# A decoder block with split-float products: where the operands of its float32r matmuls lie within 512 bytes of a partition

## What was changed

The constant `GAP` is gone, the rows of `dp_hi`, `dp_lo`, `x2_hi` and `x2_lo` follow each other closely, and three tensors that nothing reads or writes are allocated ahead of `gu_hi` (192 bytes), `dp_hi` (320 bytes) and `x2_hi` (800 bytes). With them every stationary operand of the two large float32r products starts at 416 by 512 bytes and every moving one at 352. No instruction is added, removed or moved on any engine. Writes into `dp_hi`, `dp_lo`, `x2_hi` and `x2_lo` keep their element counts.

```diff
@@ -44,7 +44,6 @@
 TWO_PI = 6.2831850
 HALF_PI = 1.57079625
-GAP = 12
 
@@ -149,11 +148,13 @@
         gu_raw = sb("gu_raw", [P, DC, GUW])
+        sb("before_gu", [P, 48])
         gu_hi, gu_lo = sb("gu_hi", [P, DC, 2, EH], F32R), sb("gu_lo", [P, DC, 2, EH], F32R)
 
         router_w = sb("router_w", [P, DC, 2 * E], F32R)
         dp_raw = sb("dp_raw", [P, HC, D])
-        dp_hi, dp_lo = [sb(n, [P, HC, D + GAP], F32R)[:, :, 0:D] for n in ("dp_hi", "dp_lo")]
+        sb("before_dp", [P, 80])
+        dp_hi, dp_lo = sb("dp_hi", [P, HC, D], F32R), sb("dp_lo", [P, HC, D], F32R)
@@ -193,7 +194,8 @@
 
-        x2_hi, x2_lo = [sb(n, [P, 2, DC, S + GAP], F32R)[:, :, :, 0:S] for n in ("x2_hi", "x2_lo")]
+        sb("before_x2", [P, 200])
+        x2_hi, x2_lo = sb("x2_hi", [P, 2, DC, S], F32R), sb("x2_lo", [P, 2, DC, S], F32R)
```

## The computation

```python
x = _layernorm(x + ssm(x))                       # diagonal state space, 32 complex states
x = _layernorm(x + smooth_quant_expert(x, ...))  # int8-like products, one expert per sequence
# the last block, h = x as [1024, 256], E = 8, H = 176
logits = h @ router_w.T
vals, idx = lax.top_k(softmax(logits), 2)        # normed to shares: combine [T, E]
for e in range(E):
    gate, up = split(h @ gate_up_proj[e].T, 2)
    out += combine[:, e] * ((silu(gate) * up) @ down_proj[e].T)
x = _layernorm(x + out)
```

## The kernel as it stood

| operand | before | after |
|---|---|---|
| `gu_hi`, `gu_lo` (stationary, every block) | 224 | 416 |
| `hid_hi`, `hid_lo` (stationary, every block) | 64 | 416 |
| `x2_hi` (moving): sequences 0 and 2, c = 0, 1 | 128, 176 | 352, 352 |
| `x2_hi` (moving): sequences 1 and 3, c = 0, 1 | 224, 272 | 352, 352 |
| `x2_lo` (moving): sequences 0 and 2, c = 0, 1 | 320, 368 | 352, 352 |
| `x2_lo` (moving): sequences 1 and 3, c = 0, 1 | 416, 464 | 352, 352 |
| `dp_hi` (moving), row block h = 0 to 10 | 352 + 48 h | 352 |
| `dp_lo` (moving), row block h = 0 to 10 | 384 + 48 h | 352 |
| `router_w` (moving, c = 0) | 224 | 416 |
| `ident`, `ones` (float32 transposes and fillers) | 416 | 352 |

### One profiled run, no edit

The page is one execution under the profiler, slowest core; times in us unless marked ns, Lnnn a source line. Parts: engine busy times, 40 slices in busy tenths (PEclk is TensorE's granted clock), DMA queues, the critical chain, the costliest instruction groups (busy, mean ns, idle before and its releaser), DMA issues.

```text
span 159.3 us, 3398 instructions
## 1 busy us (share of the span) xinstructions
PE 145.5 (91%) x1158; PEld 139.3 (87%) x1158; DVE 111.0 (70%) x384; ACT 86.2 (54%) x187; POOL 81.3 (51%) x132
## 2 busy tenths in 40 slices
PE   6598768987799999999999999999999999999980
PEld 6487657876699998999999999999999999999970
DVE  3998968989888979699738697857834842353342
ACT  6441498489965787536557776364554403335210
POOL 5623399587967369531139654224836023427321
PEclk9959978999999999999999999999999999999998
DMA  3999990000000363000344001025520024510001
GB/s 104 268 375 413 362 334 31 0 0 2 4 0 4 105 146 114 1 4 2 89 154 153 6 0 37 2 56 152 162 66 0 0 65 142 159 35 6 33 0 66
DMA packets 13313, 14.55 MB, mean 91 GB/s; under 512 B 1744, under 2 KB 13040, under 8 KB 13040
## 3 DMA queue, kind: packets, MB, share of 16 engines
q1 hardware_dynamic: 13296, 14.34, 28.4%
HBM read 13.25 MB, written 1.08 MB: 90 GB/s over the span
## 4 chain that ended last, share of the span: by engine, by line
PE 74%; DMA 8%; DVE 6%; ACT 4%; SPq 3%; issue 2%; POOL 1%; POOLq 0%; ACTq 0%
PE ps_gu L365 13%; PE ps_gu L366 13%; PE ps_gu L370 13%; DMA gu_raw<-in_guT 8%; PE ps_out L386 6%; PE ps_out L387 6%; PE ps_out L390 6%; PE ps_ab L399 1%; ACT gu_hi L804 1%; PE ps_ab L404 1%; PE ps_ab L515 1%; SPq L269 1%; PE ps_tr L336 1%; PE ps_tr L335 1%; PE ps_s L399 1%
## 5 line engine op out<-in xcount | busy, mean ns | idle before, releaser
L365 PE MATMUL ps_gu<-x_hi,gu_hi 128*128 128x256 f32 x176 | 46.5, 286 | 0.1
L366 PE MATMUL ps_gu<-x_hi,gu_lo 128*128 128x256 f32 x176 | 45.5, 281 | 0.0
L1216 POOL TENSOR_TENSOR gu_raw<-gu_raw 128x512 f32<-128x512 f32 (+1 forms) x24 | 28.4, 1195 | 21.9 <-DVE gu_raw L1605 14.0
L370 PE MATMUL ps_gu<-x_lo,gu_hi 128*128 128x256 f32 x176 | 35.1, 281 | 0.0
L365 PEld LDWEIGHTS ps_gu<-x_hi,gu_hi 128*128 128x128 f32 x176 | 33.2, 189 | 0.3 <-ACT x_hi L930 0.3
L366 PEld LDWEIGHTS ps_gu<-x_hi,gu_lo 128*128 128x128 f32 x176 | 33.2, 189 | 0.0
L370 PEld LDWEIGHTS ps_gu<-x_lo,gu_hi 128*128 128x128 f32 x176 | 27.0, 188 | 0.0
L1611 DVE TENSOR_TENSOR hid_lo<-gu_raw,hid_hi 128x512 fp32r<-128x512 f32 (+1 forms) x24 | 15.3, 652 | 13.9 <-ACT hid_hi L840 13.9
L840 ACT ACTIVATE hid_hi<-gu_raw 128x512 fp32r<-128x512 f32 (+1 forms) x24 | 14.3, 595 | 14.1 <-POOL gu_raw L1216 13.8
L386 PE MATMUL ps_out<-dp_hi,hid_hi 128*128 128x256 f32 x77 | 20.7, 289 | 0.0
L387 PE MATMUL ps_out<-dp_lo,hid_hi 128*128 128x256 f32 x77 | 20.1, 281 | 0.0
(11 more groups left out here) (271 smaller groups left out, 306.0 us busy)
## 6 DMA issues: line engine op xcount, KB each, us to landing
gu_raw<-in_guT SPq DMA_DIRECT2D x1, 2824.0 KB, 12.2
gu_raw<-share_rows SPq DMA_DIRECT2D x16, 128.0 KB, 3.3
dp_raw<-in_dpT SPq DMA_DIRECT2D x1, 1408.0 KB, 15.6
u_feat<-in_xT SPq DMA_DIRECT2D x4, 256.0 KB, 4.2
w_feat<-in_wT SPq DMA_DIRECT2D x4, 256.0 KB, 9.7
out<-u_feat SPq DMA_DIRECT2D x8, 128.0 KB, 1.8
gu_raw<-share_rows SPq DMA_DIRECT2D x8, 112.0 KB, 3.0
gu_raw<-share_rows SPq DMA_DIRECT2D x8, 96.0 KB, 2.9
```

What stands on the lines that cost most here:

```text
L365: pe.matmul(dst, gu_hi[:, c, kind, col], x2_hi[:, b % 2, c], start=(c == 0), stop=False)
L366: pe.matmul(dst, gu_lo[:, c, kind, col], x2_hi[:, b % 2, c], start=False, stop=False)
L370: last = pe.matmul(dst, gu_hi[:, c, kind, col], x2_lo[:, b % 2, c], start=False, stop=(c == DC - 1))
L1216: pool.tensor_tensor(hid[:, lo:hi], hid[:, lo:hi], shares[:, lo:hi], ALU.mult).then_inc(hid_ready, 1)
```

## Timing with the edit

Change in run time: -1.2%.

| | before | changed |
|---|---|---|
| median, us (18 runs each) | 161.13 | 159.24 |
| lowest, highest | 159.26, 162.1 | 157.6, 161.17 |
| ratio to before, 95% interval | | 0.9879 (0.9845 to 0.9912) |

The account below looks back on a forecast made before the run. PE's distances between matmul starts were taken to bound the kernel from about 42 us. Only the float32r matmuls' term was nonzero: median 160.53 - 0.55 = 160.0 us, with an 8 in 10 range of 156.9 to 162.7.

Parts of the forecast that it names:

- What bounds the kernel: From about 42 us to the last float32r matmul at 154.50 us, time is a sum of distances between matmul starts.
- The relation counts: In gate_up and down, the moving operand's address against the next stationary one's can change a loss of 5.5 to 8 ns.
- Part 3: The 792 float32r matmuls of gate_up and down: mean distance from 118.2 to 117.5 ns, -0.55 us.
- first rival: Gate_up and down matmuls settle in a beat avoiding collisions, 112 to 115.5 ns; 157.3 us with waits handed back; chance 0.36.
- Parts 1, 2 and 5: Unchanged instructions, ACT, POOL and DVE writers of the moving operands, and transposes reading `ident`: each zero.
- Part 4: First float32r matmul after float32 or bfloat16 ones keeps about 0.20 us to the next start; number of switches unchanged.
- The slack: Expert chain on DVE, POOL and ACT: with PE 4 us ahead, at most some tenths handed back to waits.
- What would show it: Groups of six starts in gate_up equal in sequences 1 and 2, about 705 ns; down's groups the same length.
- The bad beat: Gate_up and down matmuls meet the collision every time, 120 to 122 ns; 162.7 us at 121; chance 0.26.
- No effect: Addresses don't matter to gate_up and down; sequences differ from something else PE meets; 160.5 us; chance 0.10.

Follow-up runs that it names:

- without pads: Uniform rows as in the changed kernel but without its three unread tensors, against the kernel before: ratio 1.0101 (1.003 to 1.0172).
- first profile: First profiled execution of the changed kernel, no further edit: 161.17 us, left out of the ratio as a slow execution.
- the two comparisons: The changed kernel measured twice against the kernel before, no further edit the second time: ratios 0.9879 and 0.9923.
- second profile: Another profiled execution of the same changed kernel, no edit: 158.98 us, span 157.2.

## Looking back

### Why the prediction was right, point by point

**What bounds the kernel** held: from 42 us on the time is the sum of distances between starts. The table above is the test of it, since eleven layouts that differ only in where tensors lie move the time as their distances say.

**The relation counts** held and is now shown: a shift of everything by 32 bytes changes nothing, a shift of the moving operands against the stationary ones by 192 bytes costs 2.0% (1.0123 against 0.9923, compared side by side) between two kernels with equally uniform rows. The reading of the earlier trace rows as an effect of addresses, and against the other engines, was right: over whole sequences gate_up has 119.5, 117.7, 118.8 and 117.8 ns in the kernel before, in turn as the places of `x2` are, and 120.0, 119.8, 119.8 and 119.6 without pads, where all sequences have the same places.

**Part 3, the float32r matmuls**, is the term that was mis-sized. I took 118.2 ns for the present mean and 117.5 for the new one, -0.55 us. Measured are 118.4 before and 115.8 (first profile) or 116.1 (second) after: 792 x 2.3 to 2.6 ns = 1.8 to 2.1 us, against 1.9 us measured. The 117.5 was no beat at all but a value picked between three regular stretches. What the changed kernel does is between my forecast and the first rival: some two fifths of the matmuls (43% of the threes in the first profile, 36% in the second) run in the good beat, at 113.3 where I had priced 113.8, the others at 117.7, a little below the mean before. I had the mechanism of this rival (one relation lets a beat settle) but let it decide for all matmuls or none. That the same program holds two stable beats was nowhere in my cases.

**The number** came nearer than the working deserved. The forecast of 160.0 started from a median of 160.53 in three runs, and 18 runs of the same kernel gave 161.13. From there a gain of 0.55 us would have been 160.6, 1.3 us above the 159.24 measured; the low start hid 0.6 us of this. The wide range held the result since it took in both beats, and not by the 117.5 ns; the narrower one, 159 to 161.5, held 159.24 only by the low start. Over 1% faster had 0.36 and within 1% had 0.38, and the two comparisons, 1.2% and 0.8%, fall on either side of that line.

**Parts 1, 2 and 5** (instructions, writers, transposes) at zero held; ACT, DVE and POOL are busy for 85.7, 110.7 and 81.2 us against 86.2, 111.0 and 81.3 in the earlier trace rows. **Part 4** held too; the sequence of formats is as it was. **The slack** held, but not wholly: the second profile has no wait of PE behind 42 us; the first has one of 0.3 us for the expert chain (`hid_hi`, at 151 us), within the tenths that I had allowed, and the one of 1.3 us for the quantised weights, which I had not looked for.

**What would show it.** The groups of six are not equal between the sequences, as I had written they should be if addresses set the distance. Taken by the letter this would have refuted the mechanism. They are equal to one of two values instead, 680 and 707 ns, in each stretch, and gate_up and down share them. The test was too narrow for a kernel with two stable beats. What should have stayed did: the router's matmuls of the second profile are 111 to 112 ns apart, and from the last matmul's end to the end of the last DVE instruction of the earlier trace rows it takes 2.5 us in both kernels.

**The rivals.** The bad beat exists, at 120.0 ns, but at relations 0 and 256 bytes and not at 64. No effect is refuted. The router's matmuls, with 16 or 8 moving columns, are 111 ns apart; those with loads of the same size and 256 moving columns take 113.3 to 120 ns, by how the two addresses stand to each other. The Trainium skill, in TensorE: Matmul & The Clock Gate, under Step-by-step: what each phase is for, says that loading the next weights takes no read bandwidth from the running matmul. For these float32r pairs the runs don't agree with what I took from this rule, that addresses can't matter: the distance depends on them by up to 6.7 ns. By what circuit they meet is open. The experiments show that the relation by 256 bytes sets the distances that a matmul can have, not why, nor why some relations have two.

### What to carry to other kernels

When PE is busy throughout, read the distance between starts over groups of equal matmuls to the nanosecond; if it differs between stretches with the same shapes and clock, compare where their operands lie. For float32r pairs of 128 by 128 stationary and 256 moving columns, start the moving operands 64 bytes (or 192) from the stationary ones by 256 bytes, all rows alike, which here gave some 2.5 ns of 118 for 1312 unused bytes of a partition (the gaps before took 1440); in the two kernels that were 16 bytes off, it was lost. Here the right place for gate_up alone gave as much as for both products, so measure the products one by one.

### What the runs showed of the hardware that I had not expected

- Two stable beats of the same program at the same addresses, 340 ns and 353 ns for three float32r matmuls, each held for over 200 matmuls in a row, and chosen anew when a stretch begins; 36% to 43% of the threes were in the short one.
- The repetition by 256 bytes: 0 and -256 at 119.5 to 120 ns, +64, -64 and -192 at 115.7 to 116.5, -224 and +32 at 117.4.
- How sharp the good places are: 118.8 and 119.2 ns at 16 bytes to either side of the 115.8 to 116.5 at -64 (where the start 16 bytes beyond a multiple of 32 may have a part).
- Two relations that are good by themselves give 117.7 when they take turns.
